# First stage in chunks of 128 partitions by 7 rows, selection matrices six visits ahead in the first gather, and deviation ahead of scaling on ScalarE

## What was changed

The first stage works on 14 chunks of 128 partitions by 7 rows; the last chunk begins earlier so that it ends with the table's last row, overlaps the one before it by 44 rows, and its store waits for that one's. The steps of the setup stand at other places between the chunks. In the first gather a selection matrix is made six visits ahead of the addition, across the end of a group too, in 8 buffers in place of 4. On ScalarE the deviation of one block comes ahead of the scaling of the other, and VectorE's parts of the blocks move by a visit or two. The second gather's `lmax`, `diff`, `wrow`, `fwd` and `hmax` get their room in the four new buffers and in `work`. Cut to its core:

```diff
-    CP, CK = 125, 5
+    CK = 7
+    CHUNKS = -(-N // (P * CK))
+    def chunk_row(c):
+        return min(c * P * CK, N - P * CK)
...
-        x_chunks = x.rearrange("(p r) c -> p r c", p=CP)
+        def chunk_of(table, c):
+            return table[chunk_row(c):chunk_row(c) + P * CK, :].rearrange("(p j) c -> p j c", j=CK)
...
             def store(c):
                 act.wait_ge(s_h, CK * (c + 1))
+                if c == CHUNKS - 1:
+                    act.wait_ge(s_ps[(c - 1) % XB], ((c - 1) // XB + 1) * 16)
+                act.dma_start(chunk_of(table0, c), xbuf[c % XB]).then_inc(s_ps[c % XB], 16)
...
             block_ends()
+            ranks()
+            visit_steps()
+            visit_rows()
             chunk(1)
-            ranks()
-            chunk(2)
-            visit_steps()
-            chunk(3)
-            visit_rows()
-            chunk(4)
             layer_weights()
             offsets()
-            for c in range(5, 9):
+            for c in range(2, 5):
                 chunk(c)
             senders()
-            chunk(9)
             sender_columns()
-            for c in range(10, 13):
-                chunk(c)
+            chunk(5)
+            chunk(6)
             receivers()
-            chunk(13)
             receiver_columns()
-            chunk(14)
+            chunk(7)
             run_links()
-            chunk(15)
             run_tables()
-            for c in range(16, CHUNKS):
+            for c in range(8, CHUNKS):
                 chunk(c)
...
# ScalarE, one group of the first gather
                 if there(b):
                     squares_b(*b)
                     inverse_b(*b)
+                if there(a):
+                    deviation_a(*a)
+                if there(b):
                     rows_b(*b)
                 if there(a):
-                    deviation_a(*a)
                     normal_a(*a)
...
# PE, one visit
-                    nc.tensor.matmul(psum[VB[(k + i) % VIS]][:, 0:ACW], onehot[(k + i) % 4][:, :],
+                    nc.tensor.matmul(psum[VB[(k + i) % VIS]][:, 0:ACW], hot_of(k, i),
...
# VectorE, one group
+            def hot(r, k, g, i):
+                if i == 0:
+                    dve.wait_ge(s_meta0[k], r * 32 + 32)
+                if k * GV + i < HOT // 2 and later(r):
+                    dve.wait_ge(s_prod0, g * GV + i - HOT // 2 + 1)
+                nc.vector.tensor_scalar(hot_of(k, i), iota[:, :], loc_st[k][:, i:i + 1], None, ALU.is_equal).then_inc(s_hot0, 1)
...
-                for i in range(n + 2):
-                    if i < n:
-                        nc.vector.tensor_scalar(onehot[(k + i) % 4][:, :], iota[:, :], loc_st[k][:, i:i + 1], None,
-                                                ALU.is_equal).then_inc(s_hot0, 1)
-                    if i >= 2:
-                        add(k, i - 2, g * GV + (i - 2))
-                    if i == 8 and there(b):
+                for i in range(n):
+                    add(k, i, g * GV + i)
+                    if i + AHEAD < n:
+                        hot(r, k, g, i + AHEAD)
+                    elif not (isinstance(g, int) and g == GROUPS - 1):
+                        hot(r + kn // SLOTS, kn % SLOTS, g + 1, i + AHEAD - n)
+                    if i == 7 and there(b):
                         guard_b(*b)
-                    if i == 9 and there(a):
+                    if i == 8 and there(a):
                         middle(*a)
+                        statistics(*a)
+                    if i == 9 and there(b):
+                        scale_b(*b)
                     if i == 10 and there(a):
-                        statistics(*a)
-                    if i == 11 and there(b):
-                        scale_b(*b)
-                    if i == 12 and there(a):
                         shift_a(*a)
```

More of the change, by code:

```diff
@@ L46, in build_program @@
     EPAD = P + E + PAD_BACK
-    CP, CK = 125, 5
-    CR = N // CP
-    CHUNKS = CR // CK
-    assert CP * CR == N and CHUNKS * CK == CR
+    CK = 7
+    CHUNKS = -(-N // (P * CK))
     XB = 6
+    def chunk_row(c):
+        return min(c * P * CK, N - P * CK)
     def dram(name, shape, dt=fp32):
@@ L138, in build_program @@
         assert ACC_USED <= BLOCKS * ACW
-        xbuf = [ring[0:CP, c * CK * D:(c + 1) * CK * D].rearrange("p (j c) -> p j c", j=CK) for c in range(XB)]
+        xbuf = [ring[:, c * CK * D:(c + 1) * CK * D].rearrange("p (j c) -> p j c", j=CK) for c in range(XB)]
         assert XB * CK * D <= SLOTS * GV * RW
@@ L201, in build_program, with hot_of @@
         onehot = [sb(f"onehot{i}", [P, P]) for i in range(4)]
+        extra = [sb(f"extra{i}", [P, P]) for i in range(4)]
+        HOT = 8
+        AHEAD = 6
+        assert AHEAD <= LAST_VISITS and SLOTS * GV % HOT in (0, 4)
+        hot0 = onehot + extra
+        def hot_of(k, i):
+            return hot0[(k * GV + i) % HOT][:, :]
         idx_st = [sb(f"idx_st{k}", [P, GV], i32) for k in range(SLOTS)]
@@ L269, in build_program @@
         TABS0 = 3
-        x_chunks = x.rearrange("(p r) c -> p r c", p=CP)
-        h_chunks = table0.rearrange("(p r) c -> p r c", p=CP)
+        def chunk_of(table, c):
+            return table[chunk_row(c):chunk_row(c) + P * CK, :].rearrange("(p j) c -> p j c", j=CK)
         NW = 9
@@ L305, in load @@
                     sp.wait_ge(s_ps[c % XB], (c // XB) * 16)
-                sp.dma_start(xbuf[c % XB], x_chunks[:, c * CK:(c + 1) * CK, :]).then_inc(s_xl[c % XB], 16)
+                sp.dma_start(xbuf[c % XB], chunk_of(x, c)).then_inc(s_xl[c % XB], 16)
             with nc.allow_non_contiguous_dma("first receiver of each row"):
@@ L350, in deviations @@
                 act.wait_ge(s_st, CK * (c + 1))
-                nc.scalar.activation(rstd[c % 2][0:CP, :], stat[c % 2][0:CP, :, 1], ACT.Ln, bias=eps[0:CP, 0:1])\
+                nc.scalar.activation(rstd[c % 2][:, :], stat[c % 2][:, :, 1], ACT.Ln, bias=eps[:, 0:1])\
                     .then_inc(s_ln, 1)
                 act.wait_ge(s_ln, c + 1)
-                nc.scalar.activation(rstd[c % 2][0:CP, :], rstd[c % 2][0:CP, :], ACT.Exp, scale=-0.5).then_inc(s_dev, 1)
+                nc.scalar.activation(rstd[c % 2][:, :], rstd[c % 2][:, :], ACT.Exp, scale=-0.5).then_inc(s_dev, 1)
             def normal(c):
@@ L359, in normal @@
                     nc.scalar.activation(xbuf[c % XB][:, j, :], xbuf[c % XB][:, j, :], ACT.Relu,
-                                         bias=shift[c % 2][0:CP, j:j + 1], scale=rstd[c % 2][0:CP, j:j + 1])\
+                                         bias=shift[c % 2][:, j:j + 1], scale=rstd[c % 2][:, j:j + 1])\
                         .then_inc(s_h, 1)
@@ L364, in store @@
                 act.wait_ge(s_h, CK * (c + 1))
-                act.dma_start(h_chunks[:, c * CK:(c + 1) * CK, :], xbuf[c % XB]).then_inc(s_ps[c % XB], 16)
+                if c == CHUNKS - 1:
+                    act.wait_ge(s_ps[(c - 1) % XB], ((c - 1) // XB + 1) * 16)
+                act.dma_start(chunk_of(table0, c), xbuf[c % XB]).then_inc(s_ps[c % XB], 16)
             for c in range(CHUNKS + 2):
@@ L460, in statistics @@
                 for j in range(CK):
-                    norm.step(nc.vector.bn_stats(bn6[(c * CK + j) % 2][0:CP, :], xbuf[c % XB][:, j, :]))
+                    norm.step(nc.vector.bn_stats(bn6[(c * CK + j) % 2][:, :], xbuf[c % XB][:, j, :]))
                     nc.vector.memset(junk[:, 0:1], 0.0)
-                    nc.vector.bn_aggr(stat[c % 2][0:CP, j, :], bn6[(c * CK + j) % 2][0:CP, :]).then_inc(s_st, 1)
+                    nc.vector.bn_aggr(stat[c % 2][:, j, :], bn6[(c * CK + j) % 2][:, :]).then_inc(s_st, 1)
             def shifts_of(c):
@@ L468, in shifts_of @@
                 dve.wait_ge(s_dev, c + 1)
-                nc.vector.scalar_tensor_tensor(shift[c % 2][0:CP, :], stat[c % 2][0:CP, :, 0], -1.0, rstd[c % 2][0:CP, :],
+                nc.vector.scalar_tensor_tensor(shift[c % 2][:, :], stat[c % 2][:, :, 0], -1.0, rstd[c % 2][:, :],
                                                ALU.mult, ALU.mult).then_inc(s_sh, 1)
@@ L1025, in group @@
                 a, b = rank(r, k, LAG), rank(r, k, LAG + 1)
-                dve.wait_ge(s_meta0[k], r * 32 + 32)
+                kn = k + 1
                 if there(a):
                     count(*a, g * GV)
-                for i in range(n + 2):
-                    if i < n:
-                        nc.vector.tensor_scalar(onehot[(k + i) % 4][:, :], iota[:, :], loc_st[k][:, i:i + 1], None,
-                                                ALU.is_equal).then_inc(s_hot0, 1)
-                    if i >= 2:
-                        add(k, i - 2, g * GV + (i - 2))
-                    if i == 8 and there(b):
+                for i in range(n):
[5 more added lines that the diff above has]
+                    if i == 7 and there(b):
                         guard_b(*b)
-                    if i == 9 and there(a):
+                    if i == 8 and there(a):
                         middle(*a)
+                        statistics(*a)
```

(17 more changed lines are left out.)

## The computation

```python
h = jnp.maximum(_layernorm(x, axis=-1), 0.0)
seg_sum = jax.ops.segment_sum(h[src], dst, N)          # layer 0
counts = jax.ops.segment_sum(jnp.ones_like(dst, dtype=h.dtype), dst, N)
h_neigh = seg_sum / jnp.maximum(counts, 1.0)[:, None]
x = x + jnp.concatenate((h, h_neigh), axis=1) @ W_left + b_left + h @ W_right
h = jnp.maximum(_layernorm(x, axis=-1), 0.0)
y = h @ W.T + b                                        # layer 1
y = y / norm(y) * sigmoid(h @ mag_w.T + mag_b) * 1.5
scores = (y @ a_s)[src] + (y @ a_t)[dst]
ex = jnp.exp(scores - segment_max(scores, dst)[dst])
attn = ex / (segment_sum(ex, dst)[dst] + 1e-10)
x = x + to_ball(y + segment_sum(y[src] * attn[:, None], dst, N))
```

## Baseline

| what | value |
|---|---|
| median of three runs | 4684.68 us (4683.18 to 4695.86) |
| profiled execution's own time | 4695.75 us |
| its span in the profile | 4693.9 us |
| mean granted PE clock | 0.783 of full speed |
| PE busy | 3124.0 us (67%) |
| VectorE (DVE) busy | 2477.5 us (53%) |
| ScalarE (ACT) busy | 1816.0 us (39%) |
| GpSimd (POOL) busy | 3278.0 us (70%) |
| idle time of GpSimd ahead of the gathers of line 740 | 1294.3 us, 1256.0 us of it put down to "issue" |

### One profiled run, no edit

The page is one execution under the profiler, slowest core; times in us unless marked ns, Lnnn a source line. Parts: engine busy times, 40 slices in busy tenths (PEclk is TensorE's granted clock), DMA queues, the critical chain, the costliest instruction groups (busy, mean ns, idle before and its releaser), DMA issues. The chain is left out here.

```text
span 4693.9 us, 69009 instructions
## 1 busy us (share of the span) xinstructions
PE 3124.0 (67%) x9972; PEld 1992.0 (42%) x9972; DVE 2477.5 (53%) x8664; ACT 1816.0 (39%) x5309; POOL 3278.0 (70%) x3457
## 2 busy tenths in 40 slices
PE   1067777777777777777756777676777776767750
PEld 1035445445444544544433444444444444444420
DVE  4355555555555555555534444454545454544458
ACT  2201111111111111111115666666666665666656
POOL 3077777777777777777627777777777777777755
PEclk9578888888888888888767777777777777777775
DMA  4444444444444444444414444444444444444439
GB/s 152 152 118 129 131 131 128 130 132 128 128 131 126 123 127 128 125 128 128 113 48 109 109 108 109 109 109 109 108 109 109 110 109 109 109 109 109 109 104 272
DMA packets 355838, 570.97 MB, mean 122 GB/s; under 512 B 149739, under 2 KB 243556, under 8 KB 355496
## 3 DMA queue, kind: packets, MB, share of 16 engines
q0 software_dynamic: 163392, 438.99, 34.8%
q1 hardware_dynamic: 129194, 63.22, 5.1%
q10 hardware_dynamic: 62942, 66.14, 4.2%
HBM read 512.35 MB, written 57.31 MB: 121 GB/s over the span
## 5 line engine op out<-in xcount | busy, mean ns | idle before, releaser
L740 POOL DMA_INDIRECT ring<-table,idx_st x3320 | 3144.2, 947 | 1294.3 <-issue 1256.0
L940 PE MATMUL bank<-ring,onehot 128*128 128x257 f32 x3320 | 1184.7, 484 | 627.4 <-DVE onehot L1031 587.3
L1200 PE MATMUL bank<-ring,onehot 128*128 128x257 f32 x3320 | 1302.3, 529 | 193.7 <-ACT onehot L1256 193.3
L940 PEld LDWEIGHTS bank<-ring,onehot 128*128 128x128 f32 x3320 | 690.9, 231 | 1001.5 <-DVE onehot L1031 801.4
L1364 DVE SCALAR_TENSOR_TENSOR acc<-acc,fcol,bank 128x257 f32 x1660 | 800.2, 482 | 568.1 <-PE bank L1200 456.6
L1021 DVE TENSOR_TENSOR acc<-acc,bank 128x257 f32 x1660 | 701.9, 423 | 704.3 <-PE bank L940 568.8
L1256 ACT ACTIVATE onehot<-work,wcol,nwcol 128x128 f32<-128x128 f32 x1660 | 801.7, 483 | 550.2 <-DVE acc L1364 528.1
L1200 PEld LDWEIGHTS bank<-ring,onehot 128*128 128x128 f32 x3320 | 756.8, 254 | 523.1 <-ACT onehot L1256 338.5
L1249 ACT ACTIVATE work<-iota,loc_st 128x128 f32<-128x128 f32 x1660 | 634.2, 388 | 14.7 <-ACT nwcol L1240 0.2
L1031 DVE TENSOR_SCALAR onehot<-iota,loc_st 128x128 f32<-128x128 f32 x1660 | 480.6, 303 | 0.6 <-DVE acc L1056 0.6
L1169 PE MATMUL bank<-ident,ring 128*17 128x128 f32 x98 | 37.1, 378 | 438.4 <-DMA ring<-table,idx_st 438.4
(11 more groups left out here) (247 smaller groups left out, 2289.5 us busy)
## 6 DMA issues: line engine op xcount, KB each, us to landing
ring<-table,idx_st POOLq DMA_INDIRECT x3320
table<-work ACTq DMA_DIRECT2D x98, 129.0 KB
mid<-work ACTq DMA_DIRECT2D x98, 128.0 KB, 2.6
ring<-table SPq DMA_DIRECT2D x14, 896.0 KB
ring<-mid SPq DMA_DIRECT2D x14, 896.0 KB, 7.5
ring<-in_x SPq DMA_DIRECT2D x20, 625.0 KB
table<-ring ACTq DMA_DIRECT2D x20, 625.0 KB
work<-table ACTq DMA_DIRECT2D x97, 128.0 KB
```

Of the source, the lines that this page charges most:

```text
L740: pool.indirect_dma_start(rows[:, k, i * RW:i * RW + width], None, table, bass.IndirectOffsetOnAxis(idx_st[k][:, i:i + 1], 0)).then_inc(s_ ...
L940: nc.tensor.matmul(psum[VB[(k + i) % VIS]][:, 0:ACW], onehot[(k + i) % 4][:, :], rows[:, k, i * RW:i * RW + ACW], start=True, stop=True).t ...
L1200: nc.tensor.matmul(psum[VB[(k + i) % VIS]][:, 0:ACW], onehot[(k + i) % 4][:, :], rows[:, k, i * RW:i * RW + ACW], start=True, stop=True).t ...
```

## Measured

The kernel now needs 3.4% less time.

The changed kernel takes 4527.83 us (median of four runs, 4526.46 to 4533.73), the kernel before 4685.66 us (4683.18 to 4695.86) beside it. The ratio is 0.9662, 95% interval 0.9645 to 0.9678: 158 us off. The profiled execution took 4527.01 us; its span against that of before, 4693.9 us, is 168.8 us shorter. The profiled execution of before lay near the top of its runs: 4695.75 us, ten above their median.

The account below looks back on a forecast made before the run. It took load waits on mostly idle DMA engines to bound the first stage, and GpSimd's issue, held up by PE and VectorE, the first gather. 4,685 - 95 - 85 = 4,505 us, range 4,465 to 4,560.

Parts of the forecast that it names:

- First stage: Setup chunks at the last stage's 254 GB/s: first gather starts at 125 us instead of 220.2 us, 95 us off.
- The last store: End of the first stage: the last store waits for the one before it, an estimated 5 us.
- Waits for slots: First gather: GpSimd's waits for ring slots, about 37 us of its 2,112 us, vanish.
- The lag at the end: After the first gather: of 63 us before VectorE's last count some 15 stay, for the last eleven visits.
- the margin: First gather: with six matrices ahead, work of about 13 us (VectorE) and 17 us (PE) fits a group under 21.25 us.
- The sum: Whole kernel: 4,685 us less 95 us and 85 us gives 4,505 us.
- the three terms: Savings forecast: 95 us before the first gather, 37 us of slot waits, 48 us of the gap after it.
- The way to slower: First gather: a matrix made ahead delays this group's additions, 5 us in 98 groups, about 5,080 us; slower given 0.02.

## Looking back

### Why the prediction was right, and what was off in its terms

**The main cause.** The change took 158 us off 4685.66 us, in two independent halves: with the first stage alone 85 us, with the first gather alone 72 us. The first stage got faster because a transfer over 128 partitions uses more of the DMA engines than one over 125: with three partitions more and nothing else of the change the DMA share between 60 and 90 us rose from 0.38 to 0.87, and the kernel took 4589.0 us against 4689.1 us. The first gather got faster because VectorE and PE, which took 22.1 us for a group of 17 visits (95 groups between the reciprocals of the counts at 276.71 and 2379.55 us), now take 21.4 us, and GpSimd issues a group's gathers in 21.3 us. So they neither hold up GpSimd nor lie three groups behind when it is done. What they lost before was mostly PE's wait for VectorE's selection matrices: its weight loads waited 232.9 us of 600 before and 45.6 us after.

**First stage: right, 95 us forecast, 90.8 us measured in the profile.** The step was that the stage waits for its loads while the DMA engines are mostly idle, and that chunks of 128 partitions by 7 rows would reach the 254 GB/s of the last stage. Between 60 and 90 us the changed kernel moved 263 GB/s at a DMA share of 0.77. With the chunks of 125 partitions only laid out in one piece the share stayed at 0.32 (80 to 120 us) and the start at 219.9 us; with 128 partitions by 5 rows, and the old order of the setup, the share rose to 0.87 (60 to 90 us) and the first gather started at 117.0 us. So the 128 partitions did it, and the seven rows and the new order, which come with the change, start it 12 us later.

The Trainium skill, page "DMA: Bandwidth & Descriptors", section "Why a DMA increments its semaphore by 16 and not by 1", says that a transfer is split over the largest number of engines, up to 16, that divides the outer dimension of both its sides; that is 5 for 125 and 16 for 128. The trace of before agrees: between 80 and 120 us the share is 0.32, and 0.32 of 16 is 5.1 engines.

Two terms of this step were off against each other, and that the forecast start of 125 us comes within 5 us of the measured 129.45 us is in part luck. The last store was to wait an estimated 5 us for the one before it and waited for nothing that can be seen: ScalarE scales its chunk until 124.59 us, and the store is issued at 124.62 us. And the stage does not run at one rate: between 30 and 40 us, when the second chunk has stood behind steps of the setup until 35.56 us, the DMA share is 0.07, where it is 0.59 with 128 partitions by 5 rows and the old order.

**Waits for slots: right, 37 us forecast, 35.0 us measured.** In the whole first gather GpSimd now waits for nothing but its own issue.

**The lag at the end: right in kind, too large a saving by 5 us.** Of the 63 us by which VectorE's last count came behind GpSimd's last gather, 15 were to stay, for the last eleven visits; 22.4 us stayed (2229.15 - 2206.74). The eleven visits took 12.7 us, from VectorE's first addition of them at 2216.49 us to the last count, but they began 9.7 us behind GpSimd's last gather, since the group before was not done: in this kernel PE starts a group only when all its rows have landed, and VectorE runs a full group, 23 to 31 us, behind GpSimd from the first fifth of the gather on. The steps from the last count to the second gather took 34.8 us in place of 36.6. The whole gap went from 100.3 to 57.2 us, 43.1 us off where 48 were forecast.

**The step that was too weak: the margin.** The prediction took the busy times, 13 us of VectorE and 17 us of PE in a group, as proof that the group would fit under 21.25 us once PE no longer waits for matrices, and put 0.8 us a group on the early deviation. (By its own shares of 0.59 and 0.76 the work in 21.25 us is 12.5 and 16 us; 13 and 17 belong to the 22.1 us that a group took.) Busy time did not bound the group: the same work took 22.1 us before and 22.9 us with the distance back at two visits and all else changed. That kernel took 4675.3 us, its waits for slots grew to 113.9 us, and PE's weight loads waited for a matrix 259 us of 600. With only the deviation back behind the scaling the kernel took 4563.6 us, 36 us more than the change: VectorE fell 34 us behind in the first forty groups, where the change falls 9 us behind, and ended 47 us behind. So there are not four microseconds to spare. In the change itself PE waits 33.6 us for gathered rows in 28 groups, which gives an estimate of 1.2 us a group, while it waits 88.2 us for VectorE's additions, so the two still hold each other up. The conclusion held since the change has both parts, which the prediction had counted on, but it called the smaller one 0.8 us and did not see that the pace hangs on it.

**The sum.** 4505 us were forecast, 4528 us came out. Eleven microseconds lie in the three terms (4, 2 and 5). The other eleven come from the base: the terms were read from an execution of 4695.75 us and taken off the median. The profiled spans differ by 168.8 us, the medians by 158 us. The kernel before wanders more (4679 to 4707 us in 26 later runs) than the changed one (4526 to 4534 us in four).

**The way to slower did not come.** A matrix made ahead for the next group holds up nothing that can be seen: GpSimd issued all 1,660 gathers 1.25 us apart.

**Open.** What of the 12 us in the first stage is the chunk's seven rows and what the setup's order, to which the trace points; how much of the loss at two visits ahead is due to the matrix being made behind an addition; and whether moving VectorE's parts of the blocks by a visit or two is worth anything by itself.

### What to carry to other kernels

Before sizing chunks, look at the DMA share: a stage that waits for its transfers at 0.32 of the engines is worth a trial with another shape, and a partition count of 128 in place of 125 was worth 100 us here. Where one engine issues at a fixed pace, find how far the others lag behind it over the run, not how busy they are: here a loop 4% slower than the pace (22.1 us against 21.25) was paid for twice, in waits for buffers and at the stage's end. Take the terms from the profile and the base from the same execution.

### What the runs showed of the hardware that was not expected

How much three partitions are worth: between 60 and 90 us the first stage moved 295 GB/s with chunks of 128 partitions by 5 KB and 144 GB/s with chunks of 125 partitions by 5 KB, which differ by 2% in size. And without the early deviation the four runs of one kernel spread over 30 us (4548.22 to 4578.47), with it over 7 us; what makes the spread was not tried.
